# The last stage of a two-layer network: the pair sums on the matrix engine instead of the general one

## The chip, the cores and the metric

One core of a Trainium2 chip runs the whole program. A core has five engines that run side by side and meet only at semaphores: TensorE (PE, matrix products, with PEld its weight loads), VectorE (DVE), ScalarE (ACT), GpSimd (POOL) and SyncE (SP, which here only issues transfers). The metric is device microseconds of one execution. Three runs of the kernel before gave 1087.33, 1087.8 and 1105.9 us, median 1087.8.

## The reference

The network works on x of 16 sequences by 512 tokens by 128 channels, in float32. There are two layers, and each has a mixer and a feed-forward part; behind each part the result is added to x and normalised over the channels:

```python
def _layernorm(x, axis=-1, eps=1e-05):
    m = jnp.mean(x, axis=axis, keepdims=True)
    v = jnp.var(x, axis=axis, keepdims=True)
    return (x - m) / jnp.sqrt(v + eps)
...
    x = L0_attn_x
    x = _layernorm(x + _L0_attn_ref(x, ...))    # RWKV-6 linear attention
    x = _layernorm(x + _L0_ffn_ref(x, ...))     # 8 small experts, all computed, 2 weighted
    x = _layernorm(x + _L1_attn_ref(x, ...))    # minGRU scan
    x = _layernorm(x + _L1_ffn_ref(x, ...))     # 8 experts with capacity, tokens gathered
```

The change touches only the last line. In `_L1_ffn_ref` each token goes to at most two of eight experts; its two weighted expert rows are added up (`final.at[buf].add(weighted)`), x is added, and the sum is normalised.

## The kernel before, in words

The program has three parts, one behind the other. The first, up to about 720 us at full pace and drained by 800 us, is a software pipeline over the 16 sequences that holds the first three lines of the reference; tables such as `PE_ORDER` and `DVE_ORDER` set the order of its work on each engine. It leaves x of the last line in `x3_kept` and scatters each token's row to its experts' slots in device memory. The second, from about 800 to 1040 us, takes the 32 slot tiles of 512 tokens through the experts (`experts_pe`, `experts_dve` and their like), and POOL scatters each weighted row to `parts` in device memory, where a token has two places of 128 channels, one per chosen expert (L485).

The third, the summing stage, is what the change touches. It runs over 16 rows, one per sequence; a row is 128 partitions by 4 token groups by 128 channels, 512 numbers a partition. No planner sets its order: each engine runs a function of its own in program order, and `turns` (L288) writes out the first four and the last four rows and makes a counted loop of two passes over the eight between. For each row:

- SP (`last_sp`) loads both places of every token into `part_in` [128, 2, 512], with four buffers (`DEEP`). The load of row r waits until the sum of row r-4 is made.
- POOL (`last_pool`) adds the two halves into `pair_sum` (L510), with two buffers. It makes the sum of row r+1 ahead of the power of row r (L520), which is the reciprocal root of the variance, four numbers a partition.
- DVE (`last_dve`) adds the kept x into `y_rows` (L532), takes statistics of the four token groups (L535), aggregates them (L540), adds epsilon (L543), and then, for the row before, computes the shift (L547), which needs POOL's power.
- ACT (`last_act`) scales and shifts the row in four instructions (L566) and issues the store of the row (L570). It frees the `y_rows` buffer, of which there are four.

A wait between two of DVE's own steps stands where the second reads what the first wrote, for instance ahead of the statistics and of the aggregation.

PE does nothing in this stage. Its banks `mix0` and `mix1` served the experts' transposes (L333) and are free in it.

## Time and profile before

| | us |
|---|---|
| runs | 1087.33, 1087.8, 1105.9 |
| median | 1087.8 |
| the profiled execution, own time | 1100.29 |
| its span, first to last instruction | 1098.5 |
| PE busy | 889.6 (81%) |
| DVE busy | 776.2 (71%) |
| ACT busy | 563.8 (51%) |
| POOL busy | 593.6 (54%) |
| first load of the summing stage issued | 1044.39 |
| last row's four ACT instructions begin | 1094.04 |

The profile is of one execution, whose own time is 1100.29 us, 12.5 us above the median of the runs; the span leaves 1.79 us of that time outside. The summing stage, from the first load's issue to the end of the span, takes 54.1 us of it. The busy shares are means over three parts with different limits, and say nothing of the last 54 us by themselves. A line number such as L532 is a line of the kernel before; in the changed kernel lines have moved by up to twenty.

### The profile page before, as it was taken

To read this page: it belongs to the slowest core of one execution; us is meant where nothing else is said; L and a number is where in the kernel's file an instruction comes from. 1 tells how busy PE (TensorE), PEld (TensorE's weight loads), DVE (VectorE), ACT (ScalarE), POOL (GpSimd) and SP (SyncE) were. 2 spreads that over 40 slices of the span, in tenths; PEclk is the share of its full clock that TensorE was granted. 3 is DMA by queue.
4 is the path that set the end of the run, shared out by engine and by line. 5 is a ranking of instruction groups with operands and counts; after the bars stand their busy time and mean duration, and the time that the engine had idled before them with its cause. 6 is when DMAs were issued, how large, how long until landed. Compare 5 with 4: busy or idle time off the path is not lost.

```text
span 1098.5 us, 23222 instructions
## 1 busy us (share of the span) xinstructions
PE 889.6 (81%) x7872; PEld 589.6 (54%) x7872; DVE 776.2 (71%) x2143; ACT 563.8 (51%) x1436; POOL 593.6 (54%) x500
## 2 busy tenths in 40 slices
PE   5778998899989988999899898874429999999600
PEld 2345565565555555555556555542227887888400
DVE  4647888888788888777888878644227777777376
ACT  0234455454554554545535545432217888888435
POOL 1114347547466465474664755633423666666677
PEclk9998999999999999999999999965559999999855
DMA  2076910110110101101011020200012333332176
GB/s 82 21 124 99 168 45 16 59 40 19 53 33 29 45 12 58 38 19 50 10 55 39 18 76 3 82 10 2 8 37 59 89 89 92 105 114 81 42 258 203
DMA packets 48465, 68.20 MB, mean 62 GB/s; under 512 B 6390, under 2 KB 31296, under 8 KB 48288
## 3 DMA queue, kind: packets, MB, share of 16 engines
q1 hardware_dynamic: 31776, 48.40, 17.2%
q0 software_dynamic: 8192, 14.97, 4.2%
q10 hardware_dynamic: 8448, 4.20, 1.3%
q8 instruction: 27, 0.44, 0.2%
q14 instruction: 22, 0.18, 0.1%
HBM read 31.49 MB, written 38.01 MB: 63 GB/s over the span
## 4 chain that ended last, share of the span: by engine, by line
PE 53%; issue 17%; DVE 14%; POOL 8%; ACT 4%; DMA 2%; DVEq 0%; POOLq 0%; ACTq 0%; SPq 0%
PE mix L719 5%; PE wkv_banks L761 4%; PE tail L340 2%; PE tail L342 2%; PE tail L341 2%; POOL gn_rstd L1351 2%; DVE mixed L1113 2%; POOL ln_rstd L1351 2%; PE tail L817 2%; POOL slots_in L1400 2%; PE wkv_banks L371 2%; PE ffn L842 2%; PE mix L706 1%; PE ffn L678 1%; PE wkv_banks L373 1%
## 5 line engine op out<-in xcount | busy, mean ns | idle before, releaser
L485 POOL DMA_INDIRECT parts<-tile_out,tile_dest x128 | 131.9, 1031 | 99.4 <-DVE tile_out L449 67.6
L1400 POOL DMA_INDIRECT slots_in<-x_rows,slot_scatter x128 | 136.3, 1065 | 49.1 <-issue 49.1
L1351 POOL TENSOR_TENSOR ln_rstd<-ln_var,powers 128x4 f32<-128x4 f32 x48 | 48.6, 1013 | 187.1 <-DVE ln_var L1191 113.9
L1357 POOL TENSOR_TENSOR mixed<-mixed,x_in 128x512 f32<-128x512 f32 x80 | 86.6, 1094 | 69.6 <-DVE mixed L1113 69.5
L1153 DVE COPY_PREDICATED att<-mask,wkv_banks 128x512 f32<-128x512 uint32 x112 | 81.3, 726 | 48.7 <-PE wkv_banks L761 45.4
L439 DVE TENSOR_TENSOR act_low<-act_h,act_high 128x512 fp32r<-128x512 f32 x128 | 85.2, 686 | 23.5 <-ACT act_high L389 21.4
L761 PEld LDWEIGHTS wkv_banks<-recep,key 64*64 64x64 f32 x3072 | 55.2, 136 | 66.9 <-issue 65.2
L1351 POOL TENSOR_TENSOR rc<-rc_sq,powers 128x32 f32<-128x32 f32 x16 | 87.5, 5471 | 2.6 <-DVE rc_sq L1207 0.8
L389 ACT CAST act_high<-act_h 128x512 fp32r<-128x512 f32 x128 | 75.7, 620 | 0.0
L761 PE MATMUL wkv_banks<-recep,key 64*64 64x64 f32 x3072 | 68.0, 226 | 9.2 <-DVE key L1143 7.3
L719 PE MATMUL mix<-lora,lora_bz 128*128 128x512 f32 x128 | 71.1, 663 | 1.8 <-ACT lora L902 1.8
L1351 POOL TENSOR_TENSOR gn_rstd<-gn_var,powers 128x8 f32<-128x8 f32 x16 | 26.3, 1646 | 76.4 <-DVE gn_var L1180 76.4
L1113 DVE SCALAR_TENSOR_TENSOR mixed<-mix,par,dx 128x512 f32<-128x512 f32 x80 | 58.1, 742 | 10.7 <-PE mix L719 10.7
L408 ACT ACTIVATE act_h<-wkv_banks,expert_par 128x512 f32<-128x512 f32 x64 | 43.1, 688 | 28.4 <-PE wkv_banks L373 28.3
L340 PE MATMUL tail<-act_high,w_high 128*128 128x512 f32 x128 | 53.0, 414 | 0.0
L342 PE MATMUL tail<-act_high,w_low 128*128 128x512 f32 x128 | 50.2, 392 | 0.0
L341 PE MATMUL tail<-act_low,w_high 128*128 128x512 f32 x128 | 49.9, 390 | 0.0
L902 ACT ACTIVATE tanh_h<-ffn,small 128x512 f32<-128x512 f32 x32 | 22.4, 699 | 47.4 <-PE ffn L842 47.4
L449 DVE TENSOR_TENSOR tile_out<-gru,tile_gate 128x512 f32<-128x512 f32 x32 | 22.1, 690 | 32.2 <-PE gru L349 32.2
L408 ACT ACTIVATE act_h<-ffn,expert_par 128x512 f32<-128x512 f32 x64 | 44.5, 695 | 0.1
L566 ACT ACTIVATE y_out<-y_rows,shift,last_rstd 128x128 f32<-128x128 f32 x64 | 26.3, 482 | 35.1 <-DVE shift L547 34.6
L902 ACT ACTIVATE gru_sq<-gru 128x128 f32<-128x128 f32 x64 | 16.8, 277 | 53.5 <-PE gru L880 53.5
(272 smaller groups left out, 2520.7 us busy)
## 6 DMA issues: line engine op xcount, KB each, us to landing
slots_in<-empty_slot SPq DMA_DIRECT2D x8, 1040.0 KB, 18.7
tile_in<-slots_in SPq DMA_DIRECT2D x32, 260.0 KB, 2.7
parts<-no_output SPq DMA_DIRECT2D x16, 512.0 KB, 3.7
part_in<-parts SPq DMA_DIRECT2D x16, 512.0 KB, 4.6
expert_par<-experts SPq DMA_DIRECT2D x8, 514.5 KB, 4.3
x_in<-x_t SPq DMA_DIRECT2D x16, 256.0 KB, 2.8
x_res<-x_t SPq DMA_DIRECT2D x16, 256.0 KB, 2.6
out_dram<-y_out ACTq DMA_DIRECT2D x16, 256.0 KB, 3.8
```

Source lines behind the costliest of these rows:

```text
L340: mm(down_bank[:, :], w2_of(w_high, s, k), act_high[:, b, k, :], start=(k == 0), stop=False)
L389: nc.scalar.copy(act_high[:, b, m, :], act_h[:, b, m, :]).then_inc(sem["act_high_ready"], 1)
L408: nc.scalar.activation(act_h[:, b, m, :], up_banks[m][:, :], ACT.Gelu, bias=b1_of(s, m)).then_inc(sem["act_ready"], 1)
L439: v.tensor_tensor(act_low[:, b, m, :], act_h[:, b, m, :], act_high[:, b, m, :], ALU.subtract).then_inc(sem["act_split_ready"], 1)
L485: nc.gpsimd.indirect_dma_start(parts, bass.IndirectOffsetOnAxis(ap=tile_dest[:, u, r:r + 1], axis=0), tile_out[:, b, r, :], None, bounds_c ...
L719: mm(ps[:, :], lhs, rhs, start=True, stop=True).then_inc(sem["miu_ps"], 1)
L761: last = mm(by_head[q * 64:q * 64 + 64, h, c, :], key[h * 64:h * 64 + 64, tok], right[h * 64:h * 64 + 64, tok], start=True, stop=True)
L1113: stt(mixed[:, f, :], (mix0, mix1)[f % 2][:, :], p("lam", f, f + 1), dx[:, :], ALU.add, ALU.mult).then_inc(sem["mixed_part"], 1)
L1153: v.copy_predicated(att[:, :, :, :], mask[:, step, :].unsqueeze(1).unsqueeze(1).to_broadcast([P, HEADS, SUB, 64]), by_head).then_inc(sem[" ...
L1351: return g.tensor_tensor(out, in_, powers[:, which, 0:n], ALU.pow)
L1357: g.tensor_tensor(mixed[:, f, :], mixed[:, f, :], x_in[:, 1:T + 1], ALU.add).then_inc(sem["mixed_ready"], 1)
L1400: g.indirect_dma_start(slots_in, bass.IndirectOffsetOnAxis(ap=slot_scatter[:, n * SUB + c:n * SUB + c + 1], axis=0), x3_rows[:, n, c, :], ...
```

## The change

Three edits in the summing stage. PE makes the pair sum: two products with the identity matrix into one bank, the second added onto the first (`start=False`), with `mix0` and `mix1` taking turns; POOL keeps only the power. DVE reads the sum from the bank. And DVE's steps are interleaved over three rows: in the turn of row r it adds x for r, aggregates r-1, takes statistics of r, adds epsilon for r-1, and shifts r-2. The statistics buffer `bn` is doubled for that.

```diff
--- before.py
+++ after.py
@@ -236,7 +236,7 @@
 
-            " parts_loaded0 parts_loaded1 parts_loaded2 parts_loaded3 pair_sum_ready comb_ready bn_ready mean_ready last_var_ready"
+            " parts_loaded0 parts_loaded1 parts_loaded2 parts_loaded3 pair_sum_ps comb_ready bn_ready mean_ready last_var_ready"
 
 
@@ -265,11 +265,10 @@
         tile_out = sb("tile_out", [P, 2, SUB, P])
 
         part_in = sb("part_in", [P, DEEP, 2, SUB * P])
-        pair_sum = sb("pair_sum", [P, 2, SUB * P])
         shift = sb("shift", [P, DEEP, SUB])
         y_rows = sb("y_rows", [P, DEEP, SUB, P])
         y_out = sb("y_out", [P, OUTS, SUB, P])
-        bn = sb("bn", [P, SUB, 6])
+        bn = sb("bn", [P, 2, SUB, 6])
         mean_var = sb("mean_var", [P, DEEP, SUB, 2])
         last_var, last_rstd = sb("last_var", [P, DEEP, SUB]), sb("last_rstd", [P, DEEP, SUB])
 
@@ -497,25 +496,30 @@
             def turn(quad, first, final):
                 for n in range(DEEP):
                     row = quad * DEEP + n
-                    past(sp, sem["pair_sum_ready"], row - DEEP + 1)
+                    past(sp, sem["pair_sum_ps"], row - DEEP + 1)
                     sp.dma_start(part_in[:, n, :, :].rearrange("p k n -> p (k n)"), parts_rows[row]).then_inc(parts_loaded[n], 16)
 
             turns(sp, B // DEEP, turn)
 
-        def last_pool(pool):
-            def sum_pair(row, n):
-                s = n % 2
-                pool.wait_ge(parts_loaded[n], (row - n) * (16 // DEEP) + 16)
-                past(pool, sem["comb_ready"], row - 1)
-                nc.gpsimd.tensor_tensor(pair_sum[:, s, :], part_in[:, n, 0, :], part_in[:, n, 1, :], ALU.add).then_inc(sem["pair_sum_ready"], 1)
-
-            sum_pair(0, 0)
+        pair_banks = (mix0, mix1)
+
+        def last_pe(pe):
+            pe.wait_ge(sem["exp_out_ready"], E1 * tiles_per)
 
             def turn(quad, first, final):
                 for n in range(DEEP):
                     row = quad * DEEP + n
-                    if not (final and n == DEEP - 1):
-                        sum_pair(row + 1, (n + 1) % DEEP)
+                    pe.wait_ge(parts_loaded[n], (row - n) * (16 // DEEP) + 16)
+                    past(pe, sem["comb_ready"], row - 1)
+                    pe.matmul(pair_banks[n % 2][:, :], p("ident"), part_in[:, n, 0, :], start=True, stop=False)
+                    pe.matmul(pair_banks[n % 2][:, :], p("ident"), part_in[:, n, 1, :], start=False, stop=True).then_inc(sem["pair_sum_ps"], 1)
+
+            turns(pe, B // DEEP, turn)
+
+        def last_pool(pool):
+            def turn(quad, first, final):
+                for n in range(DEEP):
+                    row = quad * DEEP + n
                     pool.wait_ge(sem["last_var_ready"], row + 1)
                     nc.gpsimd.tensor_tensor(last_rstd[:, n, :], last_var[:, n, :], powers[:, 0, 0:SUB], ALU.pow).then_inc(sem["last_rstd_ready"], 1)
 
@@ -524,21 +528,28 @@
         def last_dve(dve):
             v = nc.vector
 
-            def statistics(row, n):
-                dve.wait_ge(sem["pair_sum_ready"], row + 1)
+            def combine(row, n):
+                dve.wait_ge(sem["pair_sum_ps"], row + 1)
                 past(dve, sem["y_out_ready"], row - DEEP + 1)
                 kept = x3_kept[:, row, :, :] if isinstance(row, int) else x3_kept[:, bass.ds(row, 1), :, :]
                 kept = kept.rearrange("p c n -> p (c n)") if isinstance(row, int) else kept.rearrange("p o c n -> p (o c n)")
-                v.tensor_tensor(y_rows[:, n, :, :].rearrange("p c n -> p (c n)"), pair_sum[:, n % 2, :], kept, ALU.add).then_inc(sem["comb_ready"], 1)
+                v.tensor_tensor(y_rows[:, n, :, :].rearrange("p c n -> p (c n)"), pair_banks[n % 2][:, :], kept, ALU.add).then_inc(sem["comb_ready"], 1)
+
+            def statistics(row, n):
                 dve.wait_ge(sem["comb_ready"], row + 1)
+                past(dve, sem["mean_ready"], row - 1)
                 for c in range(SUB):
-                    ins = v.bn_stats(bn[:, c, :], y_rows[:, n, c, :])
+                    ins = v.bn_stats(bn[:, n % 2, c, :], y_rows[:, n, c, :])
                 ins.then_inc(sem["bn_ready"], 1)
+
+            def aggregate(row, n):
                 dve.wait_ge(sem["bn_ready"], row + 1)
                 dve.sem_inc(sem["passed"], 1)
                 for c in range(SUB):
-                    ins = v.bn_aggr(mean_var[:, n, c, :], bn[:, c, :])
+                    ins = v.bn_aggr(mean_var[:, n, c, :], bn[:, n % 2, c, :])
                 ins.then_inc(sem["mean_ready"], 1)
+
+            def variance(row, n):
                 dve.wait_ge(sem["mean_ready"], row + 1)
                 v.tensor_scalar(last_var[:, n, :], mean_var[:, n, :, 1], EPS, None, ALU.add).then_inc(sem["last_var_ready"], 1)
 
@@ -549,11 +560,19 @@
             def turn(quad, first, final):
                 for n in range(DEEP):
                     row = quad * DEEP + n
+                    combine(row, n)
+                    if not (first and n == 0):
+                        aggregate(row - 1, (n - 1) % DEEP)
                     statistics(row, n)
                     if not (first and n == 0):
-                        shifts(row - 1, (n - 1) % DEEP)
+                        variance(row - 1, (n - 1) % DEEP)
+                    if not (first and n <= 1):
+                        shifts(row - 2, (n - 2) % DEEP)
 
             turns(dve, B // DEEP, turn)
+            aggregate(B - 1, DEEP - 1)
+            variance(B - 1, DEEP - 1)
+            shifts(B - 2, DEEP - 2)
             shifts(B - 1, DEEP - 1)
 
         def last_act(act):
@@ -894,6 +913,7 @@
 
             pipeline(pe, (mix, wkv, ffn, gru), PE_ORDER)
             experts_pe(pe)
+            last_pe(pe)
 
 
         @block.scalar
```

DVE in one of the four turns written out at the end, before. Each instruction from the statistics on uses the one ahead of it, and the shift is that of the row before.

```order
L532 TENSOR_TENSOR y_rows<-pair_sum,x_kept 128x512 [waits y_out_ready,pair_sum_ready]
L535 BN_STATS bn<-y_rows 128x6 [waits comb_ready]
L535 BN_STATS bn<-y_rows 128x6 x3
L540 BN_AGGR mean_var<-bn 128x2 [waits bn_ready]
L540 BN_AGGR mean_var<-bn 128x2 x3
L543 TENSOR_SCALAR last_var<-mean_var 128x4 [waits mean_ready]
L547 SCALAR_TENSOR_TENSOR shift<-mean_var,last_rstd 128x4 [waits last_rstd_ready]
```

The same turn of DVE in the changed kernel:

```order
L536 TENSOR_TENSOR y_rows<-mix,x_kept 128x512 [waits y_out_ready,pair_sum_ps]
L549 BN_AGGR mean_var<-bn 128x2 [waits bn_ready]
L549 BN_AGGR mean_var<-bn 128x2 x3
L542 BN_STATS bn<-y_rows 128x6 [waits mean_ready,comb_ready]
L542 BN_STATS bn<-y_rows 128x6 x3
L554 TENSOR_SCALAR last_var<-mean_var 128x4 [waits mean_ready]
L558 SCALAR_TENSOR_TENSOR shift<-mean_var,last_rstd 128x4 [waits last_rstd_ready]
```

The aggregation has moved ahead of the statistics, since it is now that of the row before; the instructions of a turn are the same in number. Everything in the turn stands behind the add, and so behind the wait for PE's bank.

PE at the program's end in the changed kernel, behind the experts' last transposes (L348, which writes the bank `gru`), where before the program ended:

```order
L348 MATMUL gru<-par,down_t 128x128 [waits exp_out_ready,down_t_ready]
L348 MATMUL gru<-par,down_t 128x128 x3
L514 MATMUL mix<-part_in,par 128x512 [waits parts_loaded0,exp_out_ready]
L515 MATMUL mix<-part_in,par 128x512
L514 MATMUL mix<-part_in,par 128x512 [waits parts_loaded1]
L515 MATMUL mix<-part_in,par 128x512
L514 MATMUL mix<-part_in,par 128x512 [waits comb_ready,parts_loaded2]
L515 MATMUL mix<-part_in,par 128x512
```

Two products per row have been added, 32 in all; from the third row on they also wait until DVE has read the bank two rows back. On every other engine the two earlier parts of the program stand as before, and so do ACT's and SP's rows here but for the name of the semaphore that SP's loads wait for.

## Rows read from the trace of the kernel before

**Rows 1.** Waits in 1044:1098.5: engine line <- releaser: us in total, times, longest

```profile
ACT y_out L566 <- DVE shift L547: 34.6, 15, 21.5
...
POOL pair_sum L510 <- DMA part_in<-parts: 5.0, 1, 5.0
```

**Rows 2.** Chain of waits, 1040:1098.5: its shares by line

```profile
by line: DVE bn L535 24.2%; DVE y_rows L532 20.5%; issue 10.8%; DVE mean_var L540 10.7%; DMA part_in<-parts 6.4%; ACT y_out L566 5.6%; DVE last_var L543 4.0%; DMA parts<-tile_out,tile_dest 3.7%; POOL parts L485 3.3%; DVE shift L547 2.2%; PO
```

**Rows 3.** Timeline, the stage's start: start us, us, engine line op out<-in [idle]

```profile
1048.19 2.53 POOL L510 TENSOR_TENSOR pair_sum<-part_in 128x512 f32<-128x512 f32 x2 [5.03 <-DMA part_in<-parts]
1049.48 1.79 DVE L532 TENSOR_TENSOR y_rows<-pair_sum,x_kept 128x512 f32<-128x512 f32 x1 [13.78 <-POOL pair_sum L510]
...
1055.78 1.65 ACT L566 ACTIVATE y_out<-y_rows,shift,last_rstd 128x128 f32<-128x128 f32 x4 [21.52 <-DVE shift L547]
```

**Rows 4.** Timeline, a late row of the stage: pair sum beside last_var

```profile
1088.17 1.25 POOL L510 TENSOR_TENSOR pair_sum<-part_in 128x512 f32<-128x512 f32 x1
...
1088.78 0.67 DVE L543 TENSOR_SCALAR last_var<-mean_var 128x4 f32<-128x4 f32 x1
```

**Rows 5.** Timeline, DVE, one turn of the counted loop

```profile
1079.02 0.71 DVE L532 TENSOR_TENSOR y_rows<-pair_sum,x_kept 128x512 f32<-128x512 f32 x1
...
1079.76 0.87 DVE L535 BATCH_NORM_STATS2 bn<-y_rows 128x6 f32<-128x128 f32 x4
...
1080.78 0.38 DVE L540 BATCH_NORM_AGGREGATE mean_var<-bn 128x2 f32<-128x6 f32 x4
...
1081.19 0.17 DVE L543 TENSOR_SCALAR last_var<-mean_var 128x4 f32<-128x4 f32 x1
1081.27 0.15 DVE L547 SCALAR_TENSOR_TENSOR shift<-mean_var,last_rstd 128x4 f32<-128x4 f32 x1
...
1081.46 0.72 DVE L532 TENSOR_TENSOR y_rows<-pair_sum,x_kept 128x512 f32<-128x512 f32 x1
```

**Rows 6.** Timeline, ACT and its DMA issues: loop, then the last two rows

```profile
1076.73 1.65 ACT L566 ACTIVATE y_out<-y_rows,shift,last_rstd 128x128 f32<-128x128 f32 x4 [0.99 <-DVE shift L547]
...
1078.54 0.38 ACTq L570 DMA_DIRECT2D out_dram<-y_out  x1
...
1079.09 1.65 ACT L566 ACTIVATE y_out<-y_rows,shift,last_rstd 128x128 f32<-128x128 f32 x4 [0.71 <-DVE shift L547]
...
1091.88 1.65 ACT L566 ACTIVATE y_out<-y_rows,shift,last_rstd 128x128 f32<-128x128 f32 x4 [0.69 <-DVE shift L547]
...
1093.56 0.38 ACTq L570 DMA_DIRECT2D out_dram<-y_out  x1
1094.04 1.65 ACT L566 ACTIVATE y_out<-y_rows,shift,last_rstd 128x128 f32<-128x128 f32 x4 [0.51 <-ACT y_out L566]
```

**Rows 7.** Timeline, PE: float32 products at the lower and the upper clock

```profile
766.45 2.08 PE L858 MATMUL ffn<-hid,folded 128*128 128x512 f32 x2
768.32 1.92 PE L859 MATMUL ffn<-hid,folded 128*128 128x512 f32 x2
...
300.64 1.93 PE L719 MATMUL mix<-lora,lora_bz 128*128 128x512 f32 x4
```

**Rows 8.** Stretches: us, busy of PE PEld DVE ACT POOL, PEclk, DMA share, GB/s

```profile
718.00:727.00 9.00, 8.64 (x32) 6.56 (x33) 4.84 (x20) 1.84 (x6) 1.64 (x1) 0.50 0.01 2
727.00:730.00 3.00, 3.00 (x7) 0.86 (x5) 0.86 (x2) 0.66 (x6) 1.01 (x1) 0.98 0.00 0
763.70:770.20 6.50, 6.47 (x7) 1.96 (x7) 0.40 (x4) 0.00 (x0) 0.00 (x0) 0.50 0.00 0
...
826.00:829.20 3.20, 3.16 (x8) 2.49 (x9) 1.19 (x2) 0.90 (x2) 0.00 (x0) 0.52 0.34 83
```

**Rows 9.** The same view in the summing stage

```profile
1061.55:1071.67 10.12, 0.00 (x0) 0.00 (x0) 8.73 (x45) 6.81 (x17) 9.23 (x9) 0.50 0.91 268
1071.67:1081.46 9.79, 0.00 (x0) 0.00 (x0) 8.73 (x45) 6.26 (x16) 8.70 (x9) 0.50 1.02 343
```

**Rows 10.** Groups by line, 800:1040, DVE: an operation that reads a PSUM bank

```profile
L435 DVE TENSOR_TENSOR tile_low<-mix,tile_high 128x512 fp32r<-128x512 f32 x32 | 21.8, 681 | 0.0
```

## The prediction

> **What bounds the kernel now.** I read the waits of the last 54 us first, then the chain of waits, then the timeline row by row, since the page's shares are means over the whole program. In the summing stage ACT waits 34.6 us for DVE's shifts, while POOL waits for a load only once, 5.0 us, before the first row [rows 1]. The chain of waits gives its largest shares to DVE's statistics and add, 24.2% and 20.5%; ACT has 5.6% [rows 2]. So DVE's turn sets the pace. In the counted loop a turn takes 2.44 us (1079.02 to 1081.46), nearly all of it work: the add 0.71, statistics 0.87, aggregation 0.38, epsilon and shift some 0.1 apart. The idle parts are 0.15 us between statistics and aggregation, which waits for them (1080.63 to 1080.78), and small change [rows 5]. In rows written out POOL gets in the way as well: epsilon takes 0.67 us against 0.17 while a pair sum of 1.25 us runs [rows 4, 5], and the first add takes 1.79 us beside the second pair sum [rows 3].
>
> From the first ACT row at 1055.78 to the last at 1094.04 are 38.26 us for 15 steps, 2.55 each [rows 3, 6]. From 1094.04 to the end of the span, 1098.5, there are 4.46 us: the last four ACT instructions, the store's issue and its landing. I make the sum in three pieces: when ACT's first row begins, how fast the 15 steps follow, and this end. The end doesn't change.
>
> **The change, part by part.**
>
> *PE's pair sums.* Two float32 products a row. One product of 128x512 stands as two records (x2). At the lower clock two following products start 1.87 us apart, and both together took 3.79 (766.45 to 770.24); at the upper clock two took 1.93 [rows 7]. PE has then been idle, and its granted clock is 0.50 throughout the stage [rows 9]. Row 0 can start at 1048.19, when its load has landed [rows 3], and so ends at about 1052.0; a further row at the lower clock costs 2 x 1.87 = 3.74, one at the upper 1.9. While the clock is low PE is busy without a break: 3.74 us is longer than DVE's turn, so its bank is free in time, and the first four loads are issued at once.
>
> When does the clock rise? The trace has three answers. Between 826.0 and 829.2 PE ran 3.16 us, and the mean of 0.52 says that the clock rose at its end; between 718 and 727 it ran 8.64 us at 0.50 and only then went up (0.98 in the next 3 us); between 763.7 and 770.2 it ran 6.47 us of such float32 products at 0.50 and stopped before any rise [rows 8]. So between one and four rows at 1.2 GHz. I take two, 7.5 us, between the ends. Then pair 1 is there at 1055.7, pair 2 at 1057.6. At 1.9 us a row PE is ahead of everything else from there.
>
> *DVE's turn.* It reads the bank instead of an SBUF buffer; the operation most like it, an add-like step with one operand in a bank, takes 0.68 us [rows 10] against 0.71, so nothing is added. Added up from its parts the turn costs at least 0.69 + 0.38 + 0.87 + 0.08 + 0.08 = 2.10 us if no wait is left, and 2.44 if all stay [rows 5]. The waits between a step and the next have another row's work in them now, so I take 2.15. POOL's sums, and the 0.5 us they cost epsilon in a written-out row [rows 4], are gone. POOL keeps 1.02 us of power per row, less than a turn, with a turn to spare before the shift needs it.
>
> *The extra latency.* The shift of a row now stands at the end of the turn two rows later. DVE's turn 1 starts at 1055.75 and its turn 2, for which pair 2 is waiting, at 1057.95; the shift of row 0 ends about 2.15 later, and ACT's first row starts at **1060.2** where it started at 1055.78: **+4.4 us**.
>
> *ACT's pace.* With DVE at 2.15 ACT becomes the bound. It can't start a row before the last is stored: 1.65 us of work, a wait for its own end, the issue of 0.38. In the last two rows it was alone on the path, and the step was 2.16 (1091.88 to 1094.04); in the loop, where more register instructions stand in the way, at most 1.65 + 0.16 + 0.38 + 0.17 = 2.36 (1076.73 to 1079.09) [rows 6]. Eight steps in the loop and seven outside: 8 x 2.36 + 7 x 2.16 = **34.0 us** against 38.26: **-4.3 us**.
>
> *SP and the loads.* A load is issued behind the same event, the pair sum, and the loads run four rows ahead; POOL never waited for one again after the first [rows 1]. At 2.27 us a row they have 9 us from issue to need. But the transfer engines are nearly full: 1.02 of their time and 343 GB/s in the loop's later half, 0.91 and 268 in the earlier [rows 9]. A row moves 512 KB in and 256 KB out, 0.79 MB: 2.29 us at 343 GB/s, and 2.67 at 268/0.91 = 295 GB/s. Beside an ACT pace of 2.27 that is no slack, but reads and writes overlap fully only in the middle, so I cost it at nothing in the sum and keep 2.67 as a rival. The Trainium skill ("DMA: Bandwidth & Descriptors", Where 436 GB/s comes from) names about 358 GB/s as a core's share of device memory; the 343 above agrees, and by the page's figure the row would be estimated at 2.2 us and the sum would be the same.
>
> Sum: +4.4 - 4.3 = **+0.1 us** on the profiled execution's 1100.29. That execution is 12.5 us slower than the median of the runs; nothing in the stage tells why, so I carry the difference of +0.1 over to the median: 1087.9, call it 1088.
>
> Ends of the main case. Low: the clock rises within the first row, pair 1 is there at 1053.9, ACT's first row at 1058.3 (-1.9), and all steps take 2.16 (-1.6): 1084.4. High: four rows at the low clock (ACT's first row +1.5, its second +1.4) and 2.36 everywhere (+1.4): 1092.2.
>
> **The rivals.**
>
> 1. *The clock never rises; slower.* Place: PE in all 16 rows. Price: 3.74 us a row, the last add at 1052.0 + 15 x 3.74 = 1108.1. Behind it the power of row 14 waits until epsilon, about 2.0 us on, then 1.0 of power, the shift, ACT's row 14 (step 2.16) and 15, and the 4.46: some 9.9 us, end at 1118.0, +19.5, that is 1107. It decides once the step of PE, 3.74, stays over 2.27. For it: 6.47 us of these very products without a rise [rows 8]. Against it: busy stretches on both sides of that one did lift the clock. If PE also loses a little at each row's start (2.08 against 1.87 a product [rows 7]) the rows cost 4.16, 6.3 us more, which is past 2%.
>
> 2. *The clock rises and falls again.* Once warm, PE works 1.9 of each 2.27 us and waits for a bank. Half of the 14 rows left at 3.74 instead of 2.27 cost 10 us: 1098. Against it, PE is still busy for five sixths of the time; for it, the trace shows busy stretches that lift the clock late or not at all [rows 8]. The Trainium skill ("TensorE: Matmul & The Clock Gate", A second HAM failure mode: psum-queue depth-cycling) tells of a kernel that goes round its banks in each iteration and whose clock swings between the levels because of it; no run here shows it.
>
> 3. *The transfers bind.* At 2.45 to 2.67 us a row, 15 steps take 36.8 to 40 us: +2.8 to +6.0, 1091 to 1094. For it the share of 1.02; against it that loads were never waited for.
>
> 4. *No waits are gained on DVE*, so the step stays at 2.44 and only the late start is left: 36.6 - 38.26 + 4.4 = +2.7, 1091.
>
> **How the numbers follow.** Main case 0.66; rival 1 0.10; rival 2 0.08; rival 3 0.08; rival 4 0.04; something in other parts of the program, or the spread of the runs, 0.04. The likeliest is the main case: 1088 us. The range reaches from a little below its low end over rivals 2, 3 and 4: 1083 to 1099, which leaves out rival 1 and some of the last. About 2% (22 us) is what a measurement of this kernel tells from no change. The stage is 54 us, so a gain of 22 would need a step near 1 us: 0.01. Slower by over 2% is rival 1 with its losses at each row: 0.04. Same: 0.95.
>
> **What would show it.** PE's first pairs as rows of about 3.7 us at clock 0.50, then of 1.9 at 1.00; ACT's first row near 1060; ACT's idle time ahead of its rows no longer put down to DVE but to itself; epsilon at 0.17 in every row. A PEclk of 0.50 through the whole stage is rival 1, a mixed one rival 2, PE waiting for loads rival 3. The prediction is wrong if the stage ends more than some 6 us from where it ended, or if the experts' part, which the change leaves alone, moves.

## The result: 0.8% faster, and most of it ahead of the stage that was changed

The changed kernel has a median of 1089.25 us over 19 runs (1079.1 to 1101.04), the kernel before 1097.1 over 19 (1087.33 to 1105.9): a ratio of 0.9921, 95% interval 0.9893 to 0.9949. It is within 2%, and 1089.25 lies in the range that was given, but the forecast was no change and the interval leaves out 1. Ratios here count only runs within 1.5% of a kernel's fastest; as the times of one kernel turn out to spread wider than that, for a reason found below, medians over all runs stand beside them.

The profiled execution of the changed kernel took 1085.52 us, with a span of 1083.7: 14.8 us less than the one before. Cut into the pipeline up to its last full turn, the rest up to the first load of the summing stage, and that stage, the two traces compare so (stretch, length, busy time of PE, PEld, DVE, ACT and POOL with the instructions in brackets, PE's granted clock, share of the transfer engines, GB/s). The kernel before:

```profile
0.00:642.20 642.20, 565.76 (x5974) 347.05 (x5975) 495.19 (x1396) 302.25 (x902) 336.93 (x268) 0.97 0.21 50
642.20:1044.39 402.19, 323.87 (x1899) 242.51 (x1897) 242.85 (x573) 235.21 (x470) 217.81 (x200) 0.86 0.20 58
1044.39:1098.50 54.11, 0.00 (x0) 0.00 (x0) 38.20 (x176) 26.35 (x64) 38.85 (x32) 0.50 0.72 233
```

The changed kernel:

```profile
0.00:632.10 632.10, 558.01 (x5974) 342.73 (x5975) 492.56 (x1396) 302.83 (x902) 334.36 (x268) 0.98 0.23 51
632.10:1031.05 398.95, 319.20 (x1899) 239.12 (x1897) 242.92 (x573) 235.56 (x470) 217.26 (x200) 0.88 0.20 59
1031.05:1083.70 52.65, 31.66 (x64) 12.08 (x64) 30.18 (x176) 26.34 (x64) 16.11 (x16) 0.82 0.71 239
```

The stage itself is 1.5 us shorter. The pipeline is 10.1 us shorter and what follows it 3.2, though in both the instructions are the same in number on every engine. So two questions stand: what happened in the stage, and why the two parts ahead of it, which nobody touched, run faster.

**The stage after.** Its start, on PE, DVE and ACT (start, length, engine and line, operation, names, forms, idle time ahead and what ended it):

```profile
1034.87 2.04 PE L514 MATMUL mix<-part_in,par 128*128 128x512 f32 x2 [13.25 <-DMA part_in<-parts]
1036.71 1.91 PE L515 MATMUL mix<-part_in,par 128*128 128x512 f32 x2
1038.41 1.14 PE L514 MATMUL mix<-part_in,par 128*128 128x512 f32 x2
1038.65 0.69 DVE L536 TENSOR_TENSOR y_rows<-mix,x_kept 128x512 f32<-128x512 f32 x1 [16.31 <-PE mix L515]
...
1040.25 1.02 PE L514 MATMUL mix<-part_in,par 128*128 128x512 f32 x2
1040.45 0.69 DVE L536 TENSOR_TENSOR y_rows<-mix,x_kept 128x512 f32<-128x512 f32 x1 [0.19 <-PE mix L515]
1041.05 0.37 DVE L549 BATCH_NORM_AGGREGATE mean_var<-bn 128x2 f32<-128x6 f32 x4
1041.34 0.84 DVE L542 BATCH_NORM_STATS2 bn<-y_rows 128x6 f32<-128x128 f32 x4
1042.10 0.15 DVE L554 TENSOR_SCALAR last_var<-mean_var 128x4 f32<-128x4 f32 x1
1042.16 0.69 DVE L536 TENSOR_TENSOR y_rows<-mix,x_kept 128x512 f32<-128x512 f32 x1
...
1043.87 0.16 DVE L558 SCALAR_TENSOR_TENSOR shift<-mean_var,last_rstd 128x4 f32<-128x4 f32 x1
1044.07 1.65 ACT L585 ACTIVATE y_out<-y_rows,shift,last_rstd 128x128 f32<-128x128 f32 x4 [23.16 <-DVE shift L558]
```

Only the first pair runs at the lower clock; from the second one (1038.41) a product takes 0.86 us and a pair 1.71. DVE's turn is 1.71 (1040.45 to 1042.16), and 1.78 in the next one, the first with a shift in it, where it was 2.44 [rows 5]: the aggregation begins 0.60 us after the add, which takes 0.69, and the statistics 0.29 after an aggregation of 0.37. Neighbours that don't depend on each other overlap by about 0.08 us. ACT's first row begins 9.20 us after the first load has landed (1034.87); before it was 7.59 [rows 3].

In the loop ACT sets the pace, and epsilon takes 0.15 to 0.17 in every row (0.67 beside a pair sum before [rows 4]):

```profile
1052.79 1.65 ACT L585 ACTIVATE y_out<-y_rows,shift,last_rstd 128x128 f32<-128x128 f32 x4 [0.69 <-ACT y_out L585]
...
1055.67 1.65 ACT L585 ACTIVATE y_out<-y_rows,shift,last_rstd 128x128 f32<-128x128 f32 x4 [1.24 <-DMA out_dram<-y_out]
```

The waits of the stage (engine and line, releaser: us in total, times, longest), which answer to [rows 1]:

```profile
ACT y_out L585 <- DVE shift L558: 24.5, 3, 23.2
...
ACT y_out L585 <- ACT y_out L585: 6.9, 11, 0.8
DVE y_rows L536 <- ACT y_out L585: 5.4, 11, 1.0
...
ACT y_out L585 <- DMA out_dram<-y_out: 2.2, 2, 1.2
```

ACT waited 34.6 us for shifts in 15 rows; now it waits 23.2 once, ahead of row 0, and hardly again. Behind row 0 it waits for itself, twice for a store, and DVE waits for ACT to free a buffer. From the first to the last ACT row it is 35.18 us (1044.07 to 1079.25) instead of 38.26. In the middle PE's clock stays up and transfers are full:

```profile
1034.90:1038.40 3.50, 3.50 (x4) 1.44 (x5) 0.00 (x0) 0.00 (x0) 0.00 (x0) 0.50 0.82 332
1038.40:1046.00 7.60, 7.60 (x19) 3.52 (x18) 7.06 (x38) 1.65 (x4) 2.23 (x3) 0.98 0.66 212
1046.00:1066.00 20.00, 17.02 (x36) 6.00 (x36) 16.02 (x95) 13.81 (x34) 8.88 (x9) 1.00 0.99 342
```

The stage's sum is +1.6 - 3.1 = -1.5, and that is the difference of the stretches above.

### The profile page after: what moved, and what is told of

It reads as the page before. It is cut to its first block, busy times and chain, and to the rows that moved or that the text cites. A ratio compares the mean times of both kernels' runs of the same rounds, so it can differ in the third digit from the quotient of the medians.

```text
span 1083.7 us, 23354 instructions
## 1 busy us (share of the span) xinstructions
PE 908.9 (84%) x7936; PEld 593.9 (55%) x7936; DVE 765.7 (71%) x2143; ACT 564.7 (52%) x1436; POOL 567.7 (52%) x484
## 4 chain that ended last, share of the span: by engine, by line
PE 52%; issue 17%; DVE 12%; POOL 9%; ACT 6%; DMA 3%; ACTq 0%; DVEq 0%; POOLq 0%; SPq 0%
PE mix L738 4%; PE wkv_banks L780 4%; PE tail L339 2%; PE tail L341 2%; PE tail L340 2%; POOL gn_rstd L1371 2%; DVE mixed L1133 2%; ACT y_out L585 2%; POOL ln_rstd L1371 2%; PE wkv_banks L370 2%; POOL slots_in L1420 2%; PE tail L836 2%; PE ffn L861 1%; PE mix L725 1%; PE gru L899 1%
## 5 line engine op out<-in xcount | busy, mean ns | idle before, releaser
L1420 POOL DMA_INDIRECT slots_in<-x_rows,slot_scatter x128 | 133.2, 1040 | 49.1 <-issue 49.1
L780 PEld LDWEIGHTS wkv_banks<-recep,key 64*64 64x64 f32 x3072 | 54.5, 135 | 65.1 <-issue 63.4
L738 PE MATMUL mix<-lora,lora_bz 128*128 128x512 f32 x128 | 67.8, 634 | 1.8 <-ACT lora L922 1.8
```

What stands on the lines that cost most here:

```text
L738: mm(ps[:, :], lhs, rhs, start=True, stop=True).then_inc(sem["miu_ps"], 1)
L780: last = mm(by_head[q * 64:q * 64 + 64, h, c, :], key[h * 64:h * 64 + 64, tok], right[h * 64:h * 64 + 64, tok], start=True, stop=True)
L1420: g.indirect_dma_start(slots_in, bass.IndirectOffsetOnAxis(ap=slot_scatter[:, n * SUB + c:n * SUB + c + 1], axis=0), x3_rows[:, n, c, :], ...
```

## The experiments

The kernels of one group were timed on the same chip beside the kernel before, so each group has its own median of before. A table of what the profiles and runs gave stands behind the runs on the tie.

**Each half of the change alone.** Four kernels: before and changed once more, PE's products with DVE's old order, and DVE's new order with POOL's sums. For the third the edit is the new `last_pe` and the bank as an operand, while the turn keeps its order:

```diff
             def turn(quad, first, final):
                 for n in range(DEEP):
                     row = quad * DEEP + n
+                    combine(row, n)
                     statistics(row, n)
+                    aggregate(row, n)
+                    variance(row, n)
                     if not (first and n == 0):
                         shifts(row - 1, (n - 1) % DEEP)
```

For the fourth the turn is the change's, PE does nothing, and POOL sums two rows ahead, since the interleaved turn would else wait for it:

```diff
             sum_pair(0, 0)
+            sum_pair(1, 1)
...
-                    if not (final and n == DEEP - 1):
-                        sum_pair(row + 1, (n + 1) % DEEP)
+                    if not (final and n >= DEEP - 2):
+                        sum_pair(row + 2, (n + 2) % DEEP)
```

Expected of the kernel before:

> The kernel before, once more, for the spread of its own executions and for a second profile of it. Stage theory (the change acts only in the summing stage and gains 1 to 2 us there; the rest of the measured difference lies ahead of the stage, in what PE's clock happened to do): the stretch ahead of the summing stage's first load differs from execution to execution by 10 us and more for one and the same kernel, and the stage again takes about 54 us. Early theory (the changed program is faster ahead of the stage): that stretch again takes about 1044 us, as in the first profile of this kernel.

Of the changed kernel:

> The changed kernel, once more, timed on the same chip as the kernel before. Stage theory: the ratio comes out nearer to 1 than 0.992, about 0.998; the stage takes about 53 us and the stretch ahead of it varies by 10 us without regard to the change. Early theory: ratio about 0.992 again, stage 53 us, and the stretch ahead of it about 1031 us.

Of the products alone:

> Only the first half of the change: the sums on PE, DVE's steps in the order of the kernel before. Stage theory: DVE's turn is 2.45 us as in the loop of the kernel before, in written-out rows too since POOL's sums are gone; ACT's first row comes 8.4 us after the first load has landed (7.6 before, 9.2 after), then 15 x 2.45 = 36.8: stage about 53.5 us, between the two. Early theory: the same stage, but ahead of it about 1031 us, since PE has the same work at its end as in the changed kernel.

Of the order alone:

> Only the second half: DVE interleaved over three rows, the sums still on POOL, made two rows ahead of the power. POOL then needs 1.26 + 1.02 us and two waits a row, some 2.5 us, and becomes the bound: stage about 52 to 54 us. If DVE and POOL hold each other up as in the first rows of the kernel before (1.79 for 0.69), more, up to 57 us. Stage theory: ahead of the stage anything between 1030 and 1045 us. Early theory: 1044 us, since PE's program is that of the kernel before.

Measured: medians 1093.5, 1082.9, 1084.1 and 1081.5 us (12 runs each; before beside them 1094.65 over 35). The ratios are 1.0046 (0.9991 to 1.0101), 0.9993 (0.9935 to 1.0052), 0.9984 (0.9927 to 1.0041) and 0.9975 (0.9928 to 1.0022). The stage took 53.9, 54.1, 53.0 and 54.5 us. By the ratios none differs from before. By the medians all three edited kernels are some 10 us lower, with stages of 53.0 to 54.5 us against 53.9. So the gain is not the stage's, and either half of the change brings it without the other. Neither of the two theories held as it was put: the early one missed the order alone, whose first load came at 1030.4 and not at 1044, and the stage theory missed that all three edited kernels are lower. One of the 12 runs of the changed kernel took 1887.28 us, and one of the kernel with the larger buffer further down 1754.99; both are in the medians, and nothing on record explains them.

**What differs in the pipeline.** Two kinds of turns stand in the profile of before itself, here those from 332.09 and from 374.71 us. DVE in both:

```profile
336.97 0.48 DVE L1143 TENSOR_TENSOR key<-key,total 128x256 f32<-128x256 f32 x1
...
379.59 0.42 DVE L1143 TENSOR_TENSOR key<-key,total 128x256 f32<-128x256 f32 x1
```

POOL in both, its first scatter (an issue of a transfer) and the `mixed` adds behind the eighth:

```profile
337.00 1.04 POOL L1400 DMA_INDIRECT slots_in<-x_rows,slot_scatter  x1 [0.18 <-issue]
...
346.98 2.16 POOL L1357 TENSOR_TENSOR mixed<-mixed,x_in 128x512 f32<-128x512 f32 x2
...
379.62 1.30 POOL L1400 DMA_INDIRECT slots_in<-x_rows,slot_scatter  x1 [0.18 <-issue]
...
390.40 2.15 POOL L1357 TENSOR_TENSOR mixed<-mixed,x_in 128x512 f32<-128x512 f32 x2
```

In both turns the product on DVE and the scatter on POOL start 4.9 us into the turn and within 0.03 us of each other. In one the product takes 0.48 and the scatter 1.04; in the other 0.42 and 1.30. In the second the third and the eighth scatter are longer too (1.22, 1.27), and the adds start 15.69 us into the turn instead of 14.89. The turn is 0.8 us longer, or 2.2 when a wait of PE is followed by a stretch of 3.4 us at 1.2 GHz. Three stretches of the kernel before, a turn of 43.39 us, one of 42.62 and one of 44.83 (columns as above), and a part of the last one show it in PE's clock:

```profile
199.15:242.54 43.39, 39.18 (x428) 24.46 (x427) 35.91 (x103) 22.37 (x67) 26.61 (x21) 1.00 0.13 38
332.09:374.71 42.62, 39.26 (x428) 24.43 (x427) 35.32 (x102) 22.35 (x67) 25.73 (x21) 1.00 0.12 38
374.71:419.54 44.83, 40.77 (x428) 25.41 (x427) 35.91 (x102) 22.36 (x67) 26.53 (x21) 0.96 0.11 36
...
396.00:399.40 3.40, 3.40 (x10) 1.88 (x9) 3.22 (x7) 0.02 (x1) 3.21 (x2) 0.50 0.00 0
```

Below, a slow turn is one whose eight scatters take 10.6 to 10.8 us from the first's start to the last's end instead of 9.9 to 10.0. Before has 11 of 12, the changed kernel 8.

Cut at the first scatter of the first turn, at that of the thirteenth, and at the last scatter, the two profiles compare so (columns as above). The kernel before:

```profile
0.00:160.57 160.57, 128.21 (x1324) 74.53 (x1325) 103.82 (x292) 57.60 (x167) 47.86 (x40) 0.97 0.49 91
160.57:691.51 530.94, 481.48 (x5122) 299.87 (x5121) 428.86 (x1211) 268.27 (x804) 317.63 (x252) 0.97 0.12 38
691.51:810.80 119.29, 68.25 (x404) 43.46 (x404) 49.90 (x171) 36.72 (x106) 56.36 (x48) 0.63 0.04 11
```

The changed kernel:

```profile
0.00:155.51 155.51, 123.36 (x1324) 71.95 (x1325) 102.70 (x292) 57.80 (x167) 47.87 (x39) 0.98 0.57 94
155.51:681.48 525.97, 478.66 (x5122) 297.90 (x5121) 427.34 (x1211) 268.69 (x804) 315.04 (x252) 0.98 0.12 39
681.48:797.40 115.92, 63.16 (x404) 40.15 (x404) 49.99 (x171) 36.78 (x106) 55.76 (x48) 0.69 0.04 11
```

The 12 full turns are the second stretch, and it is 5.0 us shorter. The filling of the pipeline ahead of it is 5.1 us shorter (PE's granted clock between 66 and 112 us is 0.89 in before and 1.00 in the changed kernel), the draining behind it 3.4. The experts' part, from the last scatter to the first load, takes 233.6 us in both. So of the 14.8 us between these two profiles, turns of two kinds can hold no more than 5.0. Over all profiles the second stretch follows the number of slow turns: 511 to 513 us with one, 518 with three or four, 521 to 531 with seven to eleven, 533 with twelve. The filling takes 154 to 163 us and the draining 116 to 120 without regard to it or to the change: of the kernels below, the one with the larger buffer has 10 slow turns and 154.4 and 115.9 us, the one with one more wait 3 slow turns and 162.6 and 120.1. What sets these two was not tested. They move the time of a single execution and the issue of its first load, and so a median over the runs says more of the turns than one profile's length.

**The tie, pushed both ways.** Why the two starts meet in every turn can be read from the turn from 374.71. DVE's step `ln_var` (L1250, start 378.19) releases POOL, and DVE goes on by itself; here DVE, then POOL:

```profile
378.43 0.73 DVE L1153 COPY_PREDICATED att<-mask,wkv_banks 128x512 f32<-128x512 uint32 x1
```

```profile
378.43 1.01 POOL L1351 TENSOR_TENSOR ln_rstd<-ln_var,powers 128x4 f32<-128x4 f32 x1 [1.79 <-DVE ln_var L1250]
```

From there it is 1.19 us to the scatter on POOL and 1.16 to the product on DVE. If the distance of these two starts decides, a nudge to either engine must turn all turns to one kind. The first kernel is before with one tiny write on DVE:

```diff
                 tt(r, r, left, ALU.mult)
+                if level == 1:
+                    v.memset(small[:, 20:21], 0.0)
                 tt(k, k, right, ALU.mult).then_inc(sem["level_scaled"], 1)
```

The second is the changed kernel with one on POOL:

```diff
                     pool.sem_inc(sem["passed"], 1)
+                    g.memset(small[:, 21:22], 0.0)
                     for c in range(SUB):
```

> The kernel before, with one tiny write on VectorE put ahead of the key product of the second level in each pipeline turn, so that this product starts some 0.1 us later and GpSimd's first scatter starts clearly ahead of it. Tie theory (a turn is slow when the first scatter and this product start within 0.03 us and the product wins): the first scatter takes about 1.04 us instead of 1.30 in nearly all 12 full turns (1 of 12 did in the profile of before, 4.90 us into the turn), the eight scatters take 9.95 us instead of 10.78, turns are mostly 42.6 us, the first load of the last stage is issued some 8 to 16 us earlier than in before (1044 to 1046), and the median over the runs is 1080 to 1087, with the last stage left as it was (54 us). Chance theory (which turns are slow has nothing to do with this pair): 11 or 12 slow turns of 12 again, first load at 1044 to 1048, median 1093 to 1097. If the tiny write only costs time: up to 2 us more than before.

> The changed kernel, with one tiny write on GpSimd put ahead of the eight scatters of each pipeline turn, so that the first scatter starts 0.05 to 0.2 us later and VectorE's key product starts ahead of it. Tie theory: the first scatter takes 1.3 us in nearly all turns (8 of 12 in the profile after), turns are 43.4 or 44.8 us and never 42.6, the first load of the last stage is issued at 1040 to 1048 instead of 1031, and the median is that of the kernel before or above it, 1093 to 1098, although the last stage keeps its 52.7 us. Chance theory: half of the turns slow as in the changed kernel, first load at 1026 to 1032, median 1083 to 1089.

Measured: 1077.7 us (6 runs), ratio 0.9869 (0.9822 to 0.9916), and 1095.0 us (12 runs), ratio 1.0024 (0.9992 to 1.0055); before beside them 1092.8 (29). Slow turns: 1 of 12 and 12 of 12. A turn of the first on DVE, then on POOL:

```profile
373.16 0.48 DVE L1145 TENSOR_TENSOR key<-key,total 128x256 f32<-128x256 f32 x1
373.18 0.06 DVE L1144 MEMSET small<- 128x1 f32 x1
```

```profile
373.19 1.04 POOL L1402 DMA_INDIRECT slots_in<-x_rows,slot_scatter  x1 [0.18 <-issue]
```

A turn of the second on DVE, then on POOL:

```profile
383.78 0.41 DVE L1163 TENSOR_TENSOR key<-key,total 128x256 f32<-128x256 f32 x1
```

```profile
383.57 0.10 POOL L1418 MEMSET small<- 128x1 f32 x1
383.84 1.26 POOL L1421 DMA_INDIRECT slots_in<-x_rows,slot_scatter  x1 [0.16 <-issue]
```

The write on DVE is in the program ahead of the product, but its record starts 0.02 us behind that of the product. It moved things by less than expected: it did not put the scatter ahead of the product, only nearer, 0.02 to 0.03 us behind it, where it was about 0.03; in the second kernel it is 0.06. The median fell by more than expected all the same (1080 to 1087 forecast). By the records' own times, in nanoseconds, the distance in the last eleven of the 12 turns is 27 to 34 in before, 24 to 41 in the changed kernel, 20 to 27 with the write on DVE, and 58 to 75 with the write on POOL. Up to 22 the scatter was the short one in every kernel, above 32 nearly always the long one, and between them both occur: in the changed kernel it is 24 to 29 in the fast ones of these turns and 25 to 41 in the slow ones. So the recorded distance by itself does not tell a turn's kind. The first kernel's pipeline up to its last full turn takes 623.6 us instead of 642.2 (2.5 of it in the filling), with the last stage of before (53.0 us); the second takes 645.0, with the last stage of the change (52.6 us), and its median is back at that of before. So the tie is shown to make this difference, in both directions, and the summing stage is not needed for it.

| kernel | slow turns of 12 | first load issued | stage | median (runs) |
|---|---|---|---|---|
| before | 11 | 1044.4 | 54.1 | 1097.1 (19) |
| before, again | 12 | 1046.5 | 53.9 | 1093.5 (12) |
| changed | 8 | 1031.1 | 52.7 | 1089.3 (19) |
| changed, again | 7 | 1026.4 | 54.1 | 1082.9 (12) |
| products alone | 8 | 1036.3 | 53.0 | 1084.1 (12) |
| order alone | 3 | 1030.4 | 54.5 | 1081.5 (12) |
| before, write on DVE | 1 | 1023.5 | 53.0 | 1077.7 (6) |
| changed, write on POOL | 12 | 1047.0 | 52.6 | 1095.0 (12) |
| before, idle products on PE | 12 | 1045.3 | 52.9 | 1093.6 (12) |
| before, DVE's program longer | 11 | 1038.5 | 55.8 | 1098.5 (12) |
| before, POOL's program longer | 11 | 1033.4 | 54.0 | 1090.0 (12) |
| before, larger buffer | 10 | 1028.5 | 52.7 | 1091.4 (12) |
| before, one more wait on DVE | 3 | 1034.0 | 53.7 | 1086.1 (12) |
| changed, DVE's program longer | 4 | 1026.8 | 52.6 | 1083.5 (12) |
| changed, write on DVE | 1 | 1020.2 | 53.1 | 1074.6 (6) |
| before, write on DVE, again | 1 | 1026.2 | 54.3 | 1078.4 (12) |
| the same, beside the next | 1 | 1019.5 | 54.2 | 1074.8 (12) |
| changed, write on DVE, again | 1 | 1014.9 | 53.4 | 1075.1 (12) |
| changed, write on DVE, PE kept warm | 1 | 1022.1 | 50.0 | 1072.9 (6) |
| changed, half of each row stored | 7 | 1035.1 | 51.6 | 1088.5 (1) |

(Slow turns, first load and stage are of one profile each, the medians of all runs; before itself had medians of 1092.8 to 1098.8 in the groups.)

**What in the change moves the tie.** The pipeline's instructions and the order in which its buffers are laid out are the same in all these kernels; those of the last stage are laid out when the pipeline's have been given back. Six kernels take up single differences.

Two products per row on PE in the kernel before, into banks that nobody reads:

```diff
+                    pe.wait_ge(sem["comb_ready"], row + 1)
+                    pe.matmul((mix0, mix1)[n % 2][:, :], p("ident"), x3_kept[...], start=True, stop=False)
+                    pe.matmul((mix0, mix1)[n % 2][:, :], p("ident"), x3_kept[...], start=False, stop=True)
```

> The kernel before, its sums left on GpSimd, with two products per row on TensorE into banks that nobody reads, each pair a row behind: TensorE has the changed kernel's code and load in the last stage, and nothing waits for it. Stage theory (the time comes from the products themselves or from the order of VectorE): last stage 54 us as in before, median 1093 to 1097. Code theory (any code added behind the pipeline shifts where the pipeline's turns fall): first load issued at 1026 to 1036 instead of 1044 to 1046 and median 1081 to 1087, with a last stage of 54 us.

Measured: 1093.6 us, ratio 1.0044 (1.0005 to 1.0084), 12 slow turns. PE's work is not it.

The stage's second turn written out instead of counted, on DVE (`turns(dve, ...)`) and in a further kernel on POOL (`turns(pool, ...)`):

```diff
-            turns(dve, B // DEEP, turn)
+            turns(dve, B // DEEP, turn, peeled=2)
```

> The kernel before with the second turn of the last stage written out on VectorE instead of counted: the same instructions are executed in the same order, only VectorE's program is longer. Code theory: the pipeline falls into its faster turns as in the three variants, first load at 1026 to 1036, median 1081 to 1087. If it needs more than code length (the products, the new order, or the buffer made double): first load at 1044 to 1047, median 1093 to 1097, last stage 54 us.

> The kernel before with the second turn of the last stage written out on GpSimd instead of counted: the same instructions run in the same order, only GpSimd's program is longer. GpSimd's program is the one that all three variants with few slow turns (the change, its products alone, its order alone) changed and that the two controls left alone. Program theory (what stands behind the pipeline in GpSimd's own program shifts its scatter by some hundredths of a us): first load at 1025 to 1036, 3 to 8 slow turns of 12, median 1080 to 1087. Otherwise: 10 to 12 slow turns, first load at 1038 to 1047, median 1092 to 1098.

Measured: 1098.5 us, ratio 1.0066 (1.0033 to 1.0099), and 1090.0 us, ratio 0.9981 (0.995 to 1.0011), 11 slow turns each. A longer program alone is not it, though the second median lies between the two that were expected. On DVE the longer program made the stage longer as well (55.8 us): epsilon, which a pair sum on POOL lengthens [rows 4], takes 0.67 us or more in 14 of the 16 rows, in the counted ones too, where in before it does in 5, and the 15 steps of ACT take 41.34 us. Why the two then meet in nearly every row is not shown.

The statistics buffer doubled, nothing else:

```diff
-        bn = sb("bn", [P, SUB, 6])
+        bn = sb("bn", [P, 2 * SUB, 6])
```

> The kernel before with the statistics buffer of the last stage made twice as large, its second half unused: the addresses of the buffers behind it are those of the changed kernel, no instruction is added. Address theory: 3 to 8 slow turns of 12, first load at 1025 to 1036, median 1080 to 1087. Otherwise: as the kernel before, first load at 1038 to 1047, median 1092 to 1098.

Measured: 1091.4 us, ratio 0.9983 (0.995 to 1.0016), 10 slow turns. The profiled execution was the fastest of its 12 runs (1083.0 us), with a short filling and a short draining. The larger buffer alone is not it; the layout is that of the order alone, since the other two edited kernels also drop `pair_sum`.

One wait that all three edited kernels have on DVE, ahead of the statistics:

```diff
                 dve.wait_ge(sem["comb_ready"], row + 1)
+                past(dve, sem["mean_ready"], row - 1)
```

> The kernel before with one more wait per row in VectorE's chain of the last stage, always met already: VectorE's program differs from before's by that wait, as it does in all three variants with few slow turns. VectorE-program theory (what follows the pipeline in VectorE's own program moves its key product against GpSimd's scatter): 3 to 8 slow turns of 12 and a median of 1080 to 1087. Otherwise: 10 to 12 slow turns and a median of 1089 to 1097.

And the changed kernel with DVE's second turn written out, the edit shown above:

> The changed kernel with the second turn of the last stage written out on VectorE: the same instructions in the same order, VectorE's program longer. VectorE-program theory: the changed kernel's advantage is gone, 10 to 12 slow turns, first load at 1036 to 1047, median 1090 to 1098 (the same edit took the kernel before from 1092.8 to 1098.5). Otherwise: 5 to 8 slow turns, median 1082 to 1089.

Measured: 1086.1 us with 3 slow turns (ratio 0.9981, 0.9939 to 1.0023) against 1093.4 for before beside it, and 1083.5 us with 4 (ratio 0.9972, 0.9929 to 1.0014). One wait in VectorE's program, executed hundreds of us later and always met, moved most of the ties in the profile, and the median with them, though the ratio's interval holds 1; a longer program did not move them back. So the first half of the VectorE-program theory held and the second fell. Over all profiles without a write, the seven of kernels that have the wait (the changed one among them) have 3 to 8 slow turns, the six of kernels that don't 10 to 12. The records show where the shift sits, in nanoseconds and as the median of the last eleven of the 12 turns: from `ln_var`'s start to the mask copy's on DVE (L1250 and L1153 above) it is 244 in all nine profiles without the wait and 249 or 250 in all eleven with it, whatever else was changed, while POOL starts 240 to 243 behind `ln_var` in all twenty. So the wait brings the product some 5 ns nearer to the scatter; the write on DVE adds some 8. How an instruction that has not run yet delays this start on DVE is **not settled**: in the traces every instruction of a pipeline turn on these two engines is the same in number and kind.

**The stage by itself.** The changed kernel with the same write on DVE, and later both kernels with it, once in separate groups and once side by side:

> The changed kernel with the tiny write on VectorE ahead of the key product of the second level, as in the run on the kernel before. Tie theory and stage theory together: fast turns in 10 to 12 of 12, first load at 1022 to 1026, last stage 52.5 to 54.1 us, profiled time 1076 to 1081, median 1074 to 1079: the stage's own gain of 0 to 1.5 us below the 1077.7 of the same write in the kernel before. If the change's order upsets what the write does: as the changed kernel, 1081 to 1089.

> The kernel before with the tiny write ahead of the key product, beside the next run in the same call: both then run the same pipeline without slow turns, and what is left between them is the changed last stage with TensorE warmed. Fast turns in 11 or 12 of 12, first load at 1020 to 1025, last stage 53.0 to 54.1 us, median 1075 to 1079.

> The kernel before with the tiny write, side by side with the changed kernel with it (next run): with the ties settled in both, what is left between them is the last stage. Median 1076 to 1080, last stage 53 to 54.3 us.

> The changed kernel with the tiny write. If the pipeline explains all but the stage's 0 to 1.5 us: 0 to 2 us below the run beside it, median 1075 to 1079. If the change has a further effect ahead of the last stage that the ties do not explain: 4 us or more below it, median 1072 to 1075.

Measured: changed 1074.6 us (ratio 0.9823, 0.9785 to 0.9861); before 1078.4 (0.9913, 0.987 to 0.9955); side by side before 1074.8 (0.9932, 0.9868 to 0.9995) and changed 1075.1 (0.9898, 0.9846 to 0.995), where before without the write had 1098.8. All with 1 slow turn. Side by side the changed kernel's median is 0.2 us the higher, across groups it is 3 to 4 lower; so with the ties settled in both nothing is left of the 8 to 12 us. The stages are 54.2 and 53.4 us in the side-by-side pair. Over the profiles the changed stage took 52.6 to 54.1 us in six kernels that have it (mean 53.1), the old one 52.7 to 54.3 in nine that keep its sums and its order (mean 53.6; the one with DVE's turn written out is left out). By that the stage's own worth is about half a microsecond, which is not clear of the spread: in four of the nine the old stage's first ACT row begins 10.0 to 10.2 us after the first load's issue, in the other five 11.1 to 11.4.

**What holds the stage.** The changed kernel, storing half of each row:

```diff
-                    act.dma_start(out[row]..., y_out[:, s, :, :])
+                    act.dma_start(out[row]...[:, 0:2, :], y_out[:, s, 0:2, :])
```

> The changed kernel storing only two of the four chunks of each output row, so that a row moves 640 KB instead of 768; the rest of the output is left out. Transfer theory (in the change, loads and stores together bind the loop: 786432 bytes at the 342 GB/s of the profile are 2.30 us a row, and rows come every 2.35): 15 steps from the first to the last row of ScalarE take 32.5 us or less (its own 2.16 a row or VectorE's 1.72), against 35.2, and ScalarE no longer waits for stores. ScalarE theory (its four instructions and the issue of the store set 2.35): 15 steps take 34.5 to 36.6 us as before.

Measured: 15 steps take 34.67 us. No wait for a store is left, and ACT still waits for itself between its rows:

```profile
1061.49 1.65 ACT L585 ACTIVATE y_out<-y_rows,shift,last_rstd 128x128 f32<-128x128 f32 x4 [0.71 <-ACT y_out L585]
1063.30 0.38 ACTq L589 DMA_DIRECT2D out_dram<-y_out  x1
1063.84 1.65 ACT L585 ACTIVATE y_out<-y_rows,shift,last_rstd 128x128 f32<-128x128 f32 x4 [0.70 <-ACT y_out L585]
```

So ACT sets the step in the loop, 2.35 us. With whole rows the 15 steps take 35.1 to 36.6 us over the six profiles of the changed stage, with 1.1 to 3.4 us of waits for stores; the step from the fifth row to the sixth is 2.7 to 4.3 us in them and 2.37 here.

Last, 14 products into a free bank on PE ahead of row 0, and the write on DVE:

```diff
             pe.wait_ge(sem["exp_out_ready"], E1 * tiles_per)
+            for _ in range(14):
+                pe.matmul(mix1[:, :], p("ident"), x3_kept[...], start=True, stop=True)
```

> The changed kernel with the tiny write ahead of the key product and 14 products into an unread bank on TensorE ahead of row 0, while it waits for the first load. Stage theory: the clock has risen before row 0, its two products take 0.86 us each instead of 1.87, VectorE's first addition comes 5.4 to 5.9 us after the load's issue instead of 7.1 to 7.6, and the last stage takes 50.5 to 52 us: 2 to 3.5 us below the kernel before with the same write, median 1072 to 1076. If the transfers set the start (rows 1 to 3 wait for their loads): row 0 is earlier but the last row is not, last stage 52.5 to 54, median 1074 to 1078.

Measured: 1072.9 us (6 runs), ratio 0.9889 (0.984 to 0.9938), against 1093.4 for before. The added products run from 1013.42, right behind the experts' last, until row 0, and the clock stays at 2.4 GHz. Row 0's two products begin at 1025.58 and 1026.54, and the add follows 5.53 us after the load's issue at 1022.07 (stretches with PE's clock, then the add on DVE):

```profile
1018.60:1025.58 6.98, 6.98 (x18) 2.86 (x16) 0.00 (x0) 0.00 (x0) 1.92 (x2) 1.00 0.41 151
1025.58:1033.00 7.42, 7.42 (x19) 3.26 (x19) 5.25 (x27) 0.06 (x1) 1.12 (x2) 1.00 0.87 303
```

```profile
1027.60 0.69 DVE L538 TENSOR_TENSOR y_rows<-mix,x_kept 128x512 f32<-128x512 f32 x1 [14.23 <-PE mix L517]
```

The stage takes 50.0 us, 3.1 below the mean of the changed stage, some 2 of it at the start and the rest in the 15 steps (34.67 with whole rows stored). This version beats the kernel before and the changed one; its lead of 2 us over the changed kernel with the write was not measured side by side.

## Why the prediction failed, step by step

**The forecast of the stage nearly held, by errors that offset each other.** It said +0.1 us; the profile gave -1.5, and the means over the profiles differ by some -0.6.

- *When the clock rises.* Mis-sized. I took two pairs at the lower clock, between one and four; it was one (PEclk 0.98 from 1038.4 on), the low end. In the other profiles of the changed stage row 1's add came 5.3 to 6.7 us after the landing, where 7.56 was forecast. Of the three stretches in [rows 8] the one of 3.16 us was near, and the one of 6.47 us of float32 products without a rise was not; what sets them apart is not shown.
- *A pair at the upper clock.* Mis-sized: 1.71 us, not 1.9. The two products of [rows 7] end one after the other in 1.93, but that counts the end of the last; a following pair starts earlier. With a turn of 2.15 on DVE it would not have mattered.
- *DVE's turn.* Mis-sized: 1.71 us, and 1.78 with a shift, where I took 2.15 and called 2.10 the least. I added the durations of the instructions as if each began when the last had ended. In the old chain each had to; independent neighbours overlap, 0.08 us at each of the places shown above.
- *ACT's first row.* These three made it +1.6 us instead of +4.4: row 0's add came 3.78 us after the landing (3.8 forecast), the next adds 5.58 and 7.29 after it (7.56 and 9.76 forecast).
- *ACT's pace.* The mechanism was right: ACT waits for itself, and 2.35 us is its step in the loop (2.36 forecast). The 15 steps took 35.18, not 34.0, and 36.6 in its other profile. Two terms are missing. Without a wait for a store they take 34.67, so 0.67 us too little stood for ACT itself: a step between the loop's two passes takes 2.63, two behind the loop 2.42 and 2.45. The other 0.5 us (1.95 in the other profile) is the stores, where I had costed the transfers at nothing; nearly all of it is in one step. Rival 3, by which they bind every row, fell: the steps are 34.67 with half the store and, in the last kernel, with the whole. Nor is 343 GB/s, by which it was priced, a ceiling here, or the 358 cited beside it: from 1053 to 1060 the changed kernel moved 395.
- *Rivals 1 and 2* did not occur: the clock rose, and from 1046 to 1066 it was 1.00. The Trainium skill ("TensorE: Matmul & The Clock Gate", A second HAM failure mode: psum-queue depth-cycling) tells of a bf16 kernel that goes round its banks in each iteration and whose clock swings between the two levels. Here PE goes round two banks, was busy for 17.02 of those 20 us, and the clock did not swing.
- *The end*, 4.46 us, is unchanged.

**The step that failed** is the last one: "nothing in the stage tells why, so I carry the difference of +0.1 over to the median". It assumed that the two earlier parts of the program stay as they are, and it rested on a median of three runs. Both were wrong. The pipeline moved by 10.1 us and what follows it by 3.2 in the profiles, nine times the stage's share; and 1087.8 was a low draw, since before has 1097.1 over 19 runs. That 1089.25 came so near to 1088 is luck: a base 9.3 us too low met a gain of 7.9 that was not forecast. The prediction's own sign of this, that the experts' part moves, did not show: that part took 233.6 us in both, and the movement was in the pipeline ahead of it. To "something in other parts of the program, or the spread of the runs" I had given 0.04. The profile of before held the sign of it: its own time was 12.5 us above the median, with turns of 42.6, 43.4 and 44.8 us in a loop of identical work. I noted the first and passed over the second.

**What the runs showed in its place.** The length of a full pipeline turn is decided by which of two instructions pays, a product on DVE or a scatter's issue on POOL, that start within a few hundredths of a microsecond of each other; the change moved that by some 5 ns and made turns fast that were slow. A write that settles it in either kernel takes the difference of the medians away. The Trainium skill ("SBUF — State Buffer", SBUF: two separate sides) says that a VectorE operation with two operands in SBUF, against a GpSimd operation that reads SBUF, shares a pair of ports with it, and that whichever starts first holds the pair for the whole instruction while the other is blocked. In the slow turns the traces agree. From the second turn on the scatter ends 1.32 to 1.34 us after the product's start in every profile, whether its own start was 0.02 us behind or, in the thirteenth turn, 0.16: it loses 0.33 us where it follows at 0.03 and 0.19 at 0.16. That is what is left of 0.36 us from the product's start, and DVE's next instruction starts after 0.33. (In the first turn it ends 1.45 to 1.46 us after the product's start, for a reason not shown.) In the fast turns they do not agree: the product ends 0.46 us after the scatter's start, so it loses 0.05 to 0.08 us, while the scatter runs on to 1.04. That it is the ports was not tested.

**Left open:** by what path one wait in the last stage delays DVE's mask copy by 5 ns, what makes the filling and the draining of the pipeline longer or shorter from one profile to the next, and why with DVE's turn written out nearly every epsilon meets a pair sum.

## What to carry to other kernels

Compare a profile stretch by stretch, also where nothing was edited; a gain whose place is not the edit is not the edit's, and halves of the change that each give the whole gain are the sign of it. Where turns of a loop with the same work differ in length, find the instructions that differ in length between them before trusting any figure smaller than that difference: here one dead write was worth more than the change. And when dependent steps of an engine are interleaved with independent ones, cost the turn by the starts of neighbours, not by the sum of durations.
